# How a block decoder seeds its score banks with masks: sixteen 32x32 tile matmuls a group, or four full ones

## The chip, the cores and the metric

The kernel runs on one core of a Trainium2 chip. The metric is the time of one launch in device microseconds, as the median of several executions. Beside it stands one profiled execution, from which every row below is taken.

## The reference, cut to what matters

Two decoder layers on x of 16 batches, 112 rows, 256 columns. Each layer is attention, attention to a second sequence, and a feed-forward block. The change touches three of these blocks, which share one piece of code. All three are self- or windowed attention with 16 heads of width 16 over 112 rows, each with a mask:

```python
# layer 0, in the feed-forward block (16 batches)
scores = jnp.einsum('bhqd,bhkd->bhqk', q, k) * HD ** (-0.5)
scores = jnp.where(causal[None, None], scores, -jnp.inf)
attn = jax.nn.softmax(scores, axis=-1)
...
# layer 1, self-attention (16 batches): the same, causal, with low-rank q, k, v
...
# layer 1, attention to the context (16 batches): keys q_pos - 64 .. q_pos
scores = jnp.where(mask, -jnp.inf, scores)
m = jnp.max(scores, axis=-1, keepdims=True)
e = jnp.exp(scores - m)
probs = e / e.sum(-1)
```

So there are 48 batch steps of masked softmax attention: n = 0 to 15 and n = 16 to 31 with the causal mask, n = 32 to 47 with a band of 65 keys.

## The kernel before, in words

Each engine runs its own program, written out by hand and ordered by semaphores. The attention of the 48 steps is a software pipeline, the function `attention` in each engine's block: n = 0 to 15 is run in one call (stage C, about 567 to 715 us of the profile), n = 16 to 47 in another (stage D, n = 16 to 31, about 1030 to 1166 us, and stage E, n = 32 to 47, about 1166 to 1312 us). Between them lies a mixture of experts. In loop step g TensorE does, in this order:

1. The masked scores of batch g (L959 to L972). Four PSUM banks (2 to 5) hold 4 heads each, 112 queries x 448. Each bank is first seeded with the mask, by `masked`, and then 32-row tile matmuls add q.k on top (L969). The banks are seeded in two pairs, each behind the exponential of one half of the batch before (`W["ex"]`).
2. Weighted values of batch g-2 (L982), the projections and transposes of other batches (L878, L320, L1010).
3. The transposed scores of batch g-1 (L1018 to L1034): the transposed mask by `masked` again, then minus the row maxima by a product of a row of ones with three bf16 parts of the maxima (L1026), then k.q (L1031). ScalarE takes exp of the four banks (L1495) into `c_pT`, which the weighted values read.
4. The maxima parts of batch g turned into rows (L1038), the first projection of batch g+3 (L320), transposes of batches g-2 and g+4 (L313).

VectorE reduces the scores of batch g to their row maxima (L1856), splits them into three parts (`three_parts`, L1804 and L1808). TensorE transposes these (L1038), ScalarE copies them to `c_nT` (L1500), and SyncE moves them from `c_nT` to where TensorE reads them (`maxima`, L529 to L533, four copies), which TensorE waits for with `W["mr"]` ahead of the transposed mask.

`masked(bank, kind)` issues four matmuls, each of 32 input rows and 32 (the last 16) output rows by 448 columns. For the four banks that is 16, one at each of the 16 tile positions of the array: row group by bank, column group by slice of queries. The masks in that layout, `blocks_all`, come as bf16 in the constants, by one copy of SyncE (L509).

`keep_busy` (L703) issues full 112x112 matmuls of 448 bf16 columns with no other purpose than to keep TensorE running.

In the records every f32 matmul is two instructions, every bf16 matmul one.

Of the kernel before, what the change touches and what calls it, by code (L numbers as in the profile page):

```python
# [25 lines left out]
BF16 = mybir.dt.bfloat16  # L26
# [6 lines left out]
P = 128  # L33
# [16 lines left out]
SLOT = 32  # L50
# [30 lines left out]
C_END = C_BANT + S  # L81
C_BLOCKS = 8 * S
C_SMALL = SLOT // 2
C_WORDS = C_BLOCKS + C_SMALL + S // 2


def bf16_words(a):

    return (a.astype(np.float32).view(np.uint32) >> 16).astype(np.uint16).view(np.float32)


def constants():

    c = np.zeros((P, C_END + C_WORDS), np.float32)
    c[:, C_ID:C_ID + P] = np.eye(P, dtype=np.float32)
    r = np.arange(S)
    c[:S, C_TRI:C_TRI + S] = r[:, None] <= r[None, :]
    c[:S, C_CAUSAL:C_CAUSAL + S] = np.where(r[None, :] <= r[:, None], 0, -BIG)
    c[:S, C_BAND:C_BAND + S] = np.where((r[None, :] <= r[:, None]) & (r[None, :] >= r[:, None] - WINDOW), 0, -BIG)
    p = np.arange(P)  # L100
    c[:, C_BM:C_BM + 8] = p[:, None] // HD == np.arange(8)[None, :]
    half = HD // 2
    freqs = (1.0 / 10000.0 ** (np.arange(half, dtype=np.float32) / half)).astype(np.float32)
    ang = r.astype(np.float32)[:, None] * freqs[None, :]
    c[:S, C_COS:C_COS + HD] = np.tile(np.cos(ang), (1, 2))
    c[:S, C_SIN:C_SIN + HD] = np.concatenate([-np.sin(ang), np.sin(ang)], 1)
    e = np.arange(4)
    c[:, C_LT:C_LT + 16] = (e[None, :] < e[:, None]).reshape(1, 16)
    c[:, C_HALF:C_HALF + 2] = ((p[:, None] // SLOT) % 2 == np.arange(2)[None, :]) * D ** -0.5
    c[:, C_PAR:C_PAR + 2] = ((p[:, None] // HD) % 2 == np.arange(2)[None, :]) * HD ** -0.5  # L110
    c[:S, C_CAUT:C_CAUT + S] = c[:S, C_CAUSAL:C_CAUSAL + S].T
    c[:S, C_BANT:C_BANT + S] = c[:S, C_BAND:C_BAND + S].T
    blocks = np.zeros((P, 4, 4, S), np.float32)
    for kind, col in enumerate((C_CAUSAL, C_BAND, C_CAUT, C_BANT)):
        for i in range(4):
            blocks[SLOT * i:SLOT * i + SLOT, kind] = c[:, col:col + S].reshape(4, SLOT, S).transpose(1, 0, 2)
    c[:, C_END:C_END + C_BLOCKS] = bf16_words(blocks.reshape(P, 16 * S))
    c[:, C_END + C_BLOCKS:C_END + C_BLOCKS + C_SMALL] = bf16_words(np.tile(np.eye(SLOT, dtype=np.float32), (4, 1)))
    c[:, C_END + C_BLOCKS + C_SMALL:] = bf16_words(np.ones((P, S), np.float32))
    return c  # L120
# [66 lines left out]
def decoder_kernel(nc, T, out):  # L187
    ctx = ExitStack()
    with ctx:
# [25 lines left out]
        ident_b = sb("ident_b", [S, S], BF16)  # L215
        masks_b = sb("masks_b", [S, 1, 4 * S], BF16)

# [47 lines left out]
        ld = sems("ld", "x0 x id cst bias a0 a1 a2 a3 bo wx mask c1 c2 gate e0 e1 e2 e3 d4 e5 b5 f6 pk")  # L265
        pre = sems("pre", "masks bias1 ctx2 pad scale m1 av rowbias scratch tern enc kn bx b6 cv")

# [120 lines left out]
        c_junk = take(S, D)  # L388
        row_maxima = take(P, 2 * S).bitcast(BF16)
        m_low = top[0]  # L390
        c_cT = [take(P, S) for _ in range(4)]
        blocks_all = room[:, 8064:8064 + C_WORDS]
        mask_block = blocks_all[:, 0:C_BLOCKS].bitcast(BF16).rearrange("p (t j s) -> p t j s", t=4, j=4)
        small_ident = blocks_all[:, C_BLOCKS:C_BLOCKS + C_SMALL].bitcast(BF16)
        ones_b = blocks_all[:, C_BLOCKS + C_SMALL:C_WORDS].bitcast(BF16)
        e_ctx = [room[:, i * KT * S:(i + 1) * KT * S].rearrange("p (k s) -> p k s", k=KT) for i in range(4)]
# [36 lines left out]
        def _(sp):  # L433
# [74 lines left out]
            sp.wait_ge(pre["ctx2"].sem, 1)  # L508
            sp.dma_start(blocks_all, T["consts"][:, C_END:C_END + C_WORDS]).then_inc(ld["mask"].sem, 16)  # L509
            for n in range(2, 4):  # L510
# [18 lines left out]
            def maxima(n):  # L529

                sp.wait_ge(W["nte"].sem, W["nte"].at(n + 1))
                for j in range(4):
                    sp.dma_start(row_maxima[SLOT * j:SLOT * j + 3, :], c_nT[12 * j:12 * j + 12, :]).then_inc(W["mr"].sem, 16)  # L533

# [58 lines left out]
        def _(pe):  # L593
# [342 lines left out]

            def masked(bank, kind):

                o = SLOT * bank
                for j in range(4):  # L940
                    n = min(SLOT, S - SLOT * j)
                    rows = pb[2 + bank][SLOT * j:SLOT * j + n, 0:4 * S].rearrange("p (h s) -> p h s", h=4)
                    T3.matmul(rows, small_ident[o:o + SLOT, 0:n], mask_block[o:o + SLOT, kind, j, :].unsqueeze(1).to_broadcast([SLOT, 4, S]),  # L943
                              start=True, stop=False, tile_position=(o, SLOT * j))

            def attention(lo, hi, first, last_step):
# [3 lines left out]
                for g in range(first, last_step):  # L950
# [8 lines left out]
                    if live(g):  # L959
                        pe.wait_ge(W["qe"].sem, W["qe"].at(g + 1))  # L960
                        for j in range(4):
                            if j % 2 == 0:
                                pe.wait_ge(W["ex"].sem, W["ex"].at(2 * (g - 1) - 1 + j // 2))
                            masked(j, g // (2 * B))
                        for k in range(KT):
# [52 lines left out]
                    if live(g - 1):  # L1018
                        n = g - 1
                        pe.wait_ge(W["mr"].sem, W["mr"].at(64 * (n + 1)))  # L1020
                        for j in range(4):
                            if j % 2 == 0:
                                pe.wait_ge(W["nb"].sem, W["nb"].at(2 * min(g + 1, hi) - 1 + j // 2))
                            masked(j, 2 + n // (2 * B))
                        for j in range(4):
                            T3.matmul(pb[2 + j][0:S, 0:4 * S], ones_b[SLOT * j:SLOT * j + 3, :],  # L1026
                                      row_maxima[SLOT * j:SLOT * j + 3, :], start=False, stop=False)
                        for k in range(KT):
# [38 lines left out]
            pe.wait_ge(pre["masks"].sem, 1)  # L1067
            pe.wait_ge(ld["mask"].sem, 32)
            attention(0, B, -2, B + 3)


# [113 lines left out]
        def _(pool):  # L1185
# [44 lines left out]
            pool.wait_ge(ld["cst"].sem, 16)  # L1230

            def phase_b(b, u, half):
                if on(b - 1):
                    spread_values(b - 1, 1 - u, half - 1 + u)
                if on(b + 2):
                    ln_rstd(Bs, b + 2, 2)
                if isinstance(b, int) and b == 0:
                    pool.wait_ge(A["xu"].sem, A["xu"].at(B))
                    g_.memset(area[:, B_OWN:B_OWN + 2 * QUAD * SCP], 1.0).then_inc(pre["ctx2"].sem, 1)
# [55 lines left out]
            pool.wait_ge(pre["cv"].sem, 2)  # L1295
            for g in range(B - 5, 3 * B + 6):
                if on(g - 4 - 2 * B):
                    n = g - 4 - 2 * B
# [26 lines left out]
        def _(act):  # L1325
# [106 lines left out]
            def attention(lo, hi, first, last_step):  # L1432
# [3 lines left out]
                for g in range(first, last_step):  # L1436
# [60 lines left out]
                    if live(g):  # L1497
                        act.wait_ge(W["nt"].sem, W["nt"].at(g + 1))
                        act.wait_ge(W["mr"].sem, W["mr"].at(64 * g))
                        a_.activation(c_nT, pb[6][0:3 * H, 0:S], ACT.Copy).then_inc(W["nte"].sem, 1)  # L1500
# [68 lines left out]
        def _(dve):  # L1569
# [3 lines left out]
            v_.memset(minus_round[:, :], -ROUND).then_inc(pre["m1"].sem, 1)  # L1573
            v_.memset(plus_round[:, :], ROUND).then_inc(pre["m1"].sem, 1)
            v_.memset(a_one, 0.0).then_inc(pre["av"].sem, 1)
            dve.wait_ge(pre["av"].sem, 1)
# [36 lines left out]
            def phase_a(p):  # L1613
# [83 lines left out]
                if p == 1:  # L1697
                    dve.wait_ge(ld["id"].sem, 16)
                    v_.tensor_copy(ident_b[:, :], cst[0:S, C_ID:C_ID + S])
                    last = v_.tensor_copy(masks_b[:, 0, :].rearrange("q (j s) -> q j s", j=4),  # L1700
                                          cst[0:S, C_CAUSAL:C_CAUSAL + S].unsqueeze(1).to_broadcast([S, 4, S]))
                    last.then_inc(pre["masks"].sem, 1)
# [90 lines left out]
            def three_parts(n):  # L1793

                dve.wait_ge(W["nb"].sem, W["nb"].at(2 * (n + 1)))
                dve.wait_ge(W["nt"].sem, W["nt"].at(n))
                def heads(t):
                    return t.rearrange("s (j h) -> s j h", j=4)

                parts = c_n3.rearrange("s (j r h) -> s r j h", j=4, r=3)  # L1800
                for i in range(2):
                    src = heads(c_nr if i else c_nb)
                    part = parts[:, i]
                    v_.tensor_scalar(part.bitcast(I32), src.bitcast(I32), -65536, None,  # L1804
                                     ALU.bitwise_and).then_inc(W["sp"].sem, 1)
                    dve.wait_ge(W["sp"].sem, W["sp"].at(4 * n + 2 * i + 1))
                    rest = parts[:, 2] if i else heads(c_nr)
                    v_.tensor_tensor(rest, src, part, ALU.subtract).then_inc(W["sp"].sem, 1)  # L1808
# [337 lines left out]
```

## Time and profile before

| | |
|---|---|
| median of 3 executions | 1337.41 us (1335.46 to 1342.54) |
| the profiled execution | 1337.41 us, of which the profile's span is 1335.3 us |
| TensorE matmul busy | 1273.5 us, 95% of the span, 14081 instructions |
| VectorE, ScalarE, GpSimd busy | 55%, 38%, 21% of the span |
| TensorE in the chain that ended last | 85% |
| mean granted TensorE clock | 0.980 of full |

The first three rows say that the median and the profiled execution agree, and that 2.1 us lie outside the span. Busy time is a union over overlapping instructions. Since matmuls overlap, what a group of them costs is read from the start of its first to the start of the next group's first, and not from the duration in the row.

### The profile page before, as it was taken

What the parts mean: (1) busy time and instruction counts of PE and PEld (TensorE: products, weight loads), DVE (VectorE), ACT (ScalarE), POOL (GpSimd) and SP (SyncE); (2) the same over time, 40 slices, a digit from 0 to 9 for tenths busy, and PEclk for the clock granted to TensorE, in tenths of its full rate; (3) what the DMA queues carried; (4) which work ended last, traced back from release to release, by engine and by line L of the source; (5) the groups of instructions that cost most, each with busy time, mean ns of one, the idle gap of its engine ahead of it and who ended that gap; (6) DMA issues with size and microseconds to landing.
All of it is one profiled execution on the core that took longest, in us unless ns stands there. A gap on an engine that the chain in (4) does not pass through costs nothing.

```text
span 1335.3 us, 34816 instructions
## 1 busy us (share of the span) xinstructions
PE 1273.5 (95%) x14081; PEld 978.3 (73%) x14081; DVE 736.9 (55%) x1730; ACT 506.6 (38%) x1074; POOL 282.2 (21%) x382
## 2 busy tenths in 40 slices
PE   7999999999999999789999999999999899999995
PEld 6778877765666666556667889999998677777764
DVE  5666666655666666368855312111112566789985
ACT  2111111111555565346656332323331444444444
POOL 2000000102112111388853000000000100234431
PEclk9999999997999999989999999999999999999998
DMA  7212210113232220012210200000000000000001
GB/s 221 60 44 56 45 28 23 30 32 56 62 66 58 57 68 14 6 30 83 70 28 12 59 1 0 0 3 0 0 0 0 3 7 4 14 18 18 18 7 56
DMA packets 48478, 45.34 MB, mean 34 GB/s; under 512 B 15408, under 2 KB 44896, under 8 KB 48336
## 3 DMA queue, kind: packets, MB, share of 16 engines
q1 hardware_dynamic: 48336, 43.33, 12.7%
q8 instruction: 104, 1.70, 0.5%
q14 instruction: 38, 0.31, 0.1%
HBM read 39.44 MB, written 2.78 MB: 32 GB/s over the span
## 4 chain that ended last, share of the span: by engine, by line
PE 85%; issue 4%; DVE 3%; DMA 2%; ACT 2%; SPq 2%; POOL 2%; DVEq 0%; ACTq 0%; POOLq 0%
PE banks L320 48%; PE banks L810 5%; PE banks L969 3%; PE banks L788 3%; PE banks L982 3%; PE banks L826 3%; PE banks L1031 3%; PE banks L313 3%; PE banks L943 2%; PE banks L655 2%; PE banks L613 2%; PE banks L1010 2%; DMA room<-Y_room 2%; SPq L497 1%; ACT area L1495 1%
## 5 line engine op out<-in xcount | busy, mean ns | idle before, releaser
L1747 DVE TENSOR_REDUCE Y_room<-banks 112x2 f32<-112x750 f32 x128 | 114.3, 936 | 48.2 <-PE banks L788 46.2
L1856 DVE TENSOR_REDUCE area<-banks 112x8 f32<-112x896 f32 x96 | 100.2, 1085 | 55.8 <-PE banks L969 55.8
L1495 ACT ACTIVATE area<-banks 112x896 f32<-112x896 f32 x96 | 82.7, 914 | 109.9 <-PE banks L1031 109.9
L320 PE MATMUL banks<-room,area 128*112 128x256 f32 (+1 forms) x384 | 120.3, 464 | 3.2 <-issue 2.9
L1998 DVE SCALAR_TENSOR_TENSOR X<-banks,area,X 128x192 f32 (+1 forms) x56 | 23.3, 418 | 165.0 <-PE banks L320 165.0
L1391 ACT ACTIVATE area<-banks,Y_room 125x896 f32<-125x896 f32 x96 | 92.4, 1004 | 53.1 <-issue 26.6
L1544 ACT ACTIVATE room<-banks 128x256 f32<-128x256 f32 x123 | 47.1, 383 | 166.1 <-PE banks L320 166.0
L320 PE MATMUL banks<-area,room 128*128 128x224 f32 x512 | 102.4, 359 | 0.6 <-ACT area L1343 0.6
L320 PE MATMUL banks<-room,l 128*128 128x256 f32 x448 | 99.4, 379 | 0.0
L320 PEld LDWEIGHTS banks<-area,room 128*128 128x128 f32 x512 | 96.9, 192 | 3.0 <-ACT area L1343 1.0
L320 PEld LDWEIGHTS banks<-room,area 128*112 128x112 f32 x384 | 67.7, 181 | 40.4 <-issue 27.3
L299 POOL TENSOR_TENSOR rstd<-mv,kcol 112x1 f32<-112x1 f32 x32 | 6.1, 190 | 423.0 <-DVE mv L1585 423.0
L320 PEld LDWEIGHTS banks<-room,l 128*128 128x128 f32 x448 | 84.9, 190 | 12.3 <-issue 0.8
L810 PE MATMUL banks<-room,area 64*125 64x224 f32 x768 | 90.9, 372 | 2.9 <-DMA room<-Y_room 2.3
L1262 POOL TENSOR_TENSOR area<-area,kcol 112x32 f32<-112x32 f32 x16 | 87.2, 5450 | 1.3
L1332 ACT ACTIVATE area<-area,minus_one 128x448 f32<-128x448 f32 x64 | 42.8, 668 | 114.7 <-DVE area L1628 114.7
L810 PEld LDWEIGHTS banks<-room,area 64*125 64x125 f32 x768 | 68.2, 187 | 23.5 <-DMA room<-Y_room 11.8
L313 PE MATMUL banks<-cst,area 112*128 112x112 f32 x416 | 64.9, 269 | 17.1 <-DVE area L308 7.7
L313 PEld LDWEIGHTS banks<-cst,area 112*128 112x128 f32 x416 | 47.6, 144 | 42.7 <-issue 36.5
L788 PE MATMUL banks<-area,room 18*112 18x375 f32 x512 | 64.1, 541 | 1.8 <-ACT area L1391 1.2
L1628 DVE TENSOR_TENSOR area<-banks,bqk 128x448 f32<-128x448 f32 x64 | 39.9, 624 | 44.8 <-PE banks L320 38.9
L1293 POOL MEMSET area<- 112x16 f32 x1 | 0.1, 128 | 289.6 <-DVE X L1998 289.6
(234 smaller groups left out, 2456.0 us busy)
## 6 DMA issues: line engine op xcount, KB each, us to landing
area<-den_scratch SPq DMA_DIRECT2D x32, 224.0 KB, 3.8
Y_room<-in_ctx SPq DMA_DIRECT2D x16, 375.0 KB
area<-in_ctxT SPq DMA_DIRECT2D x64, 93.8 KB
area<-area SPq DMA_DIRECT2D x192, 2.6 KB
l<-in_l SPq DMA_DIRECT2D x2, 1024.0 KB, 5.2
room<-in_ctxT SPq DMA_DIRECT2D x16, 112.0 KB, 2.1
out<-X SPq DMA_DIRECT2D x16, 112.0 KB, 1.9
X<-in_x SPq DMA_DIRECT2D x1, 1568.0 KB, 16.9
```

Source lines behind the costliest of these rows:

```text
L313: last = nc.tensor.transpose(dst[:, k * parts:(k + 1) * parts], src[:, k * P:(k + 1) * P], ident[0:parts, 0:parts])
L320: last = nc.tensor.matmul(dst, a, w, start=(k == 0), stop=(k == len(lhs) - 1))
L788: last = T3.matmul(pb[2 * x + r % 2][0:S, 0:SC], b_q[w][o:o + HD + 2, k, r % 2, :], b_ctx[w][o:o + HD + 2, k, 0:SC], start=True, stop=True)
L810: last = T3.matmul(pb[2 * x + e][0:KC, 2 * i * S:2 * (i + 1) * S], b_ctx[w][o:o + 2 * SLOT, k, c * KC:(c + 1) * KC], b_q[w][o:o + 2 * SLOT ...
L826: last = T3.matmul(pb[6][32 * j:32 * j + 17, t * S:(t + 1) * S], b_cv[v][:, c, 4 * t + j, :], b_pT[g][:, c, j % 2, n * S:(n + 1) * S], sta ...
L1262: g_.tensor_tensor(c_r[n % 2], c_r[n % 2], kcol[:, 0, :], ALU.pow).then_inc(W["r"].sem, 1)
L1332: a_.activation(a_e[:, g % 2, :], a_z[:, g % 2, :], ACT.Exp, bias=minus_one[:, :]).then_inc(A["ex"].sem, 1)
L1391: a_.activation(b_pT[g][:, c, :, :], banks[0:KC, 2 * x:2 * x + 2, 0:QN], ACT.Exp, bias=b_bias[v][:, c:c + 1]).then_inc(Bs["ex"].sem, 1)
L1495: a_.activation(c_pT[:, i * 8 * S:(i + 1) * 8 * S].rearrange("p (j n) -> p j n", j=2), banks[0:S, 2 + 2 * i:4 + 2 * i, 0:4 * S], ACT.Exp). ...
L1544: a_.activation(dst[:, m, :], src, ACT.Gelu).then_inc(M["ev"].sem, 1)
L1747: v_.tensor_reduce(b_nb[u][:, 4 * a + k:4 * a + k + H + 1:H], banks[0:S, 2 * x:2 * x + 2, 0:SC], AX_X, ALU.max, negate=True).then_inc(Bs[" ...
L1856: v_.tensor_reduce(c_nb[:, 8 * i:8 * i + 8].rearrange("q (j n) -> q j n", j=2), banks[0:S, 2 + 2 * i:4 + 2 * i, 0:4 * S].rearrange("q j (n ...
```

## The change: the masks of the attention banks by full matmuls

A bank is seeded by one matmul in place of four. For the scores it is the 112x112 identity times the mask repeated for 4 heads (`ident_b` by `masks_b`, 448 columns). For the transposed scores the stationary operand `ident_ones` has 115 rows, the identity and three rows of ones, and the moving operand `mask_top` has the transposed mask in rows 0 to 111 and the three parts of the row maxima in rows 112 to 114, so that mask and maxima come in with one matmul a bank. The maxima go to `mask_top` in one copy in place of four, and `three_parts` writes them part by part. The two `mask_top` buffers are filled by GpSimd (one in phase B at b = 15, one at g = 16), the other operands by VectorE. The prepared blocks are no longer among the constants, nor copied.

```diff
-            sp.dma_start(blocks_all, T["consts"][:, C_END:C_END + C_WORDS]).then_inc(ld["mask"].sem, 16)
...
             def maxima(n):
                 sp.wait_ge(W["nte"].sem, W["nte"].at(n + 1))
-                for j in range(4):
-                    sp.dma_start(row_maxima[SLOT * j:SLOT * j + 3, :], c_nT[12 * j:12 * j + 12, :]).then_inc(W["mr"].sem, 16)
+                sp.dma_start(mask_top[n // (2 * B)][S:S + 3, :], c_nT[:, :]).then_inc(W["mr"].sem, 16)
...
-            def masked(bank, kind):
-
-                o = SLOT * bank
-                for j in range(4):
-                    n = min(SLOT, S - SLOT * j)
-                    rows = pb[2 + bank][SLOT * j:SLOT * j + n, 0:4 * S].rearrange("p (h s) -> p h s", h=4)
-                    T3.matmul(rows, small_ident[o:o + SLOT, 0:n], mask_block[o:o + SLOT, kind, j, :].unsqueeze(1).to_broadcast([SLOT, 4, S]),
-                              start=True, stop=False, tile_position=(o, SLOT * j))
...
                             if j % 2 == 0:
                                 pe.wait_ge(W["ex"].sem, W["ex"].at(2 * (g - 1) - 1 + j // 2))
-                            masked(j, g // (2 * B))
+                            T3.matmul(pb[2 + j][0:S, 0:4 * S], ident_b[:, :], masks_b[:, g // (2 * B), :],
+                                      start=True, stop=False)
...
-                        pe.wait_ge(W["mr"].sem, W["mr"].at(64 * (n + 1)))
+                        pe.wait_ge(W["mr"].sem, W["mr"].at(16 * (n + 1)))
+                        if n == 2 * B:
+                            pe.wait_ge(pre["top"].sem, 2)
                         for j in range(4):
                             if j % 2 == 0:
                                 pe.wait_ge(W["nb"].sem, W["nb"].at(2 * min(g + 1, hi) - 1 + j // 2))
-                            masked(j, 2 + n // (2 * B))
-                        for j in range(4):
-                            T3.matmul(pb[2 + j][0:S, 0:4 * S], ones_b[SLOT * j:SLOT * j + 3, :],
-                                      row_maxima[SLOT * j:SLOT * j + 3, :], start=False, stop=False)
+                            T3.matmul(pb[2 + j][0:S, 0:4 * S], ident_ones[:, :],
+                                      mask_top[n // (2 * B)][:, j * 4 * S:(j + 1) * 4 * S], start=True, stop=False)
...
-            pe.wait_ge(ld["mask"].sem, 32)
+            pe.wait_ge(pre["top"].sem, 1)
             attention(0, B, -2, B + 3)
...
+            def transposed_mask(i, c):
+
+                g_.tensor_tensor(mask_top[i][0:S, :].rearrange("p (j s) -> p j s", j=H),
+                                 cst[0:S, c:c + S].unsqueeze(1).to_broadcast([S, H, S]),
+                                 cst[0:S, C_LT:C_LT + 1].unsqueeze(1).to_broadcast([S, H, S]),
+                                 ALU.add).then_inc(pre["top"].sem, 1)
+
             def phase_b(b, u, half):
+                if isinstance(b, int) and b == B - 1:
+                    transposed_mask(0, C_CAUT)
...
             for g in range(B - 5, 3 * B + 6):
+                if g == B:
+                    transposed_mask(1, C_BANT)
...
+            v_.memset(ident_ones[96:S + 3, :], 1.0).then_inc(pre["ones"].sem, 1)
...
                     v_.tensor_copy(ident_b[:, :], cst[0:S, C_ID:C_ID + S])
-                    last = v_.tensor_copy(masks_b[:, 0, :].rearrange("q (j s) -> q j s", j=4),
-                                          cst[0:S, C_CAUSAL:C_CAUSAL + S].unsqueeze(1).to_broadcast([S, 4, S]))
+                    dve.wait_ge(pre["ones"].sem, 1)
+                    v_.tensor_copy(ident_ones[0:S, :], cst[0:S, C_ID:C_ID + S])
+                    for i, c in enumerate((C_CAUSAL, C_BAND)):
+                        last = v_.tensor_copy(masks_b[:, i, :].rearrange("q (j s) -> q j s", j=4),
+                                              cst[0:S, c:c + S].unsqueeze(1).to_broadcast([S, 4, S]))
```

## Rows read from the trace of the kernel before

**Rows 1.** The page, chain that ended last, share of the span by engine
```profile
PE 85%; issue 4%; DVE 3%; DMA 2%; ACT 2%; SPq 2%; POOL 2%; DVEq 0%; ACTq 0%; POOLq 0%
```

**Rows 2.** Windows in stages D and E: stretch, its us, busy us (instructions), clock, DMA, GB/s
```profile
1050.00:1150.00 100.00, 94.50 (x1685) 70.00 (x1677) 61.97 (x169) 48.49 (x119) 10.26 (x26) 1.00 0.03 6
1170.00:1290.00 120.00, 118.93 (x2018) 90.57 (x2017) 109.41 (x301) 54.77 (x124) 50.62 (x80) 1.00 0.07 16
```

**Rows 3.** Timeline of stage C, one step: start us, us, engine, line, operation [idle before]
```profile
631.69 0.40 PE L943 MATMUL banks<-room 32*32 32x448 bf16 x16
632.03 1.05 PE L969 MATMUL banks<-area 32*112 32x112 f32 x32
...
636.39 0.40 PE L943 MATMUL banks<-room 32*32 32x448 bf16 x16
636.72 0.40 PE L1026 MATMUL banks<-area,room 3*112 3x448 bf16 x4
636.95 0.93 PE L1031 MATMUL banks<-area 32*112 32x224 f32 x16
...
640.12 0.40 PE L943 MATMUL banks<-room 32*32 32x448 bf16 x16
```

**Rows 4.** Timeline ahead of stage C: the filler of full matmuls
```profile
556.82 2.81 PE L703 MATMUL banks<-masks_b,ident_b 112*112 112x448 bf16 x14
559.47 1.88 PE L320 MATMUL banks<-wqk,area 128*112 128x512 f32 x4
```

**Rows 5.** Timeline of stage D: the score masks of one step
```profile
1106.57 0.38 PE L943 MATMUL banks<-room 32*32 32x448 bf16 x8
1107.29 0.38 PE L943 MATMUL banks<-room 32*32 32x448 bf16 x8 [0.34 <-ACT area L1495]
1107.59 1.05 PE L969 MATMUL banks<-area 32*112 32x112 f32 x32
```

**Rows 6.** Timeline: first score-mask group (unsplit), last score-mask group (second half)
```profile
568.95 0.41 PE L943 MATMUL banks<-room 32*32 32x448 bf16 x16
...
1295.60 0.38 PE L943 MATMUL banks<-room 32*32 32x448 bf16 x8 [0.34 <-ACT area L1495]
```

**Rows 7.** Timeline: four full transposes ahead of row tiles, and ahead of full products
```profile
73.35 0.55 PE L313 MATMUL banks<-cst,area 112*128 112x112 f32 x4
73.83 1.04 PE L655 MATMUL banks<-area 64*112 64x112 f32 x16
...
583.79 0.60 PE L313 MATMUL banks<-cst,area 112*128 112x112 f32 x4
584.23 1.03 PE L320 MATMUL banks<-wv,area 128*112 128x256 f32 x4
```

**Rows 8.** Timeline: maxima copies issued, and transposed masks that waited for them
```profile
631.41 2.94 SPq L533 DMA_DIRECT2D area<-area  x4
...
707.47 2.92 SPq L533 DMA_DIRECT2D area<-area  x4
...
711.48 0.41 PE L943 MATMUL banks<-room 32*32 32x448 bf16 x16 [1.17 <-DMA area<-area]
...
1045.17 0.41 PE L943 MATMUL banks<-room 32*32 32x448 bf16 x16 [0.92 <-DMA area<-area]
...
1307.61 0.41 PE L943 MATMUL banks<-room 32*32 32x448 bf16 x16 [1.47 <-DMA area<-area]
```

**Rows 9.** GpSimd: nearest group by line; timeline where the fills would stand
```profile
L1207 POOL TENSOR_TENSOR area<-Y_room,cst 125x768 f32<-125x768 f32 x8 | 11.7, 1466 | 0.0
...
512.76 0.19 POOL L1205 TENSOR_TENSOR Y_room<-Y_room,cst 125x3 f32<-125x3 f32 x1 [10.50 <-PE banks L826]
...
1041.71 0.19 POOL L1247 TENSOR_TENSOR rstd<-mv,kcol 112x1 f32<-112x1 f32 x1 [6.14 <-DVE mv L1912]
```

**Rows 10.** Timeline of VectorE in phase A: the mask's copy
```profile
76.09 0.39 DVE L1700 CAST masks_b<-cst 112x448 bf16<-112x448 f32 x1
```

**Rows 11.** Windows: a stretch behind waits near the end, columns as in Rows 2
```profile
1311.00:1316.00 5.00, 5.00 (x44) 3.95 (x44) 0.85 (x3) 1.23 (x3) 0.00 (x0) 0.50 0.00 0
```

More of the change, by code:

```diff
@@ L81 @@
 C_END = C_BANT + S
[L82 to L89, printed above, removed]
 def constants():
-    c = np.zeros((P, C_END + C_WORDS), np.float32)
+    c = np.zeros((P, C_END), np.float32)
     c[:, C_ID:C_ID + P] = np.eye(P, dtype=np.float32)
@@ L112, in constants @@
     c[:S, C_BANT:C_BANT + S] = c[:S, C_BAND:C_BAND + S].T
[L113 to L119, printed above, removed]
     return c
@@ L215, in decoder_kernel @@
         ident_b = sb("ident_b", [S, S], BF16)
-        masks_b = sb("masks_b", [S, 1, 4 * S], BF16)
+        masks_b = sb("masks_b", [S, 2, 4 * S], BF16)
+        ident_ones = sb("ident_ones", [S + 3, S], BF16)
         def xb_(b, lo=0, hi=D):
@@ L265, in decoder_kernel @@
         ld = sems("ld", "x0 x id cst bias a0 a1 a2 a3 bo wx mask c1 c2 gate e0 e1 e2 e3 d4 e5 b5 f6 pk")
-        pre = sems("pre", "masks bias1 ctx2 pad scale m1 av rowbias scratch tern enc kn bx b6 cv")
+        pre = sems("pre", "ones top masks bias1 ctx2 pad scale m1 av rowbias scratch tern enc kn bx b6 cv")
         A = sems("A", "mv pc xn xb xt xte pg pj ex ph sg sm ds nd chain den rd sc bc nm wd xu")
@@ L388, in decoder_kernel @@
         c_junk = take(S, D)
-        row_maxima = take(P, 2 * S).bitcast(BF16)
         m_low = top[0]
         c_cT = [take(P, S) for _ in range(4)]
[L392 to L395, printed above, removed]
+        mask_top = [room[0:S + 3, 8064:8064 + H * S // 2].bitcast(BF16), take(S + 3, H * S // 2).bitcast(BF16)]
         e_ctx = [room[:, i * KT * S:(i + 1) * KT * S].rearrange("p (k s) -> p k s", k=KT) for i in range(4)]
@@ L1498, in attention @@
                         act.wait_ge(W["nt"].sem, W["nt"].at(g + 1))
-                        act.wait_ge(W["mr"].sem, W["mr"].at(64 * g))
+                        act.wait_ge(W["mr"].sem, W["mr"].at(16 * g))
                         a_.activation(c_nT, pb[6][0:3 * H, 0:S], ACT.Copy).then_inc(W["nte"].sem, 1)
@@ L1796, in three_parts @@
                 dve.wait_ge(W["nt"].sem, W["nt"].at(n))
-                def heads(t):
-                    return t.rearrange("s (j h) -> s j h", j=4)
-                parts = c_n3.rearrange("s (j r h) -> s r j h", j=4, r=3)
                 for i in range(2):
-                    src = heads(c_nr if i else c_nb)
-                    part = parts[:, i]
+                    src = c_nr if i else c_nb
+                    part = c_n3[:, i * H:(i + 1) * H]
                     v_.tensor_scalar(part.bitcast(I32), src.bitcast(I32), -65536, None,
@@ L1806, in three_parts @@
                     dve.wait_ge(W["sp"].sem, W["sp"].at(4 * n + 2 * i + 1))
-                    rest = parts[:, 2] if i else heads(c_nr)
+                    rest = c_n3[:, 2 * H:3 * H] if i else c_nr
                     v_.tensor_tensor(rest, src, part, ALU.subtract).then_inc(W["sp"].sem, 1)
```

## Prediction

> **What bounds the kernel.** I read the chain that ended last first. The reader is to see there that TensorE holds 85% of it and DMA 2% [rows 1]. The change is only in the 48 attention steps, so the second view is the windows. In stage E TensorE is busy 118.93 of 120 us, in stage D 94.50 of 100 [rows 2]. The third is the timeline of a step. In stage C a step is 8.43 us (631.69 to 640.12), and no idle time stands before its mask groups [rows 3]. In stages C and E, then, TensorE time is kernel time. In stage D each step has 0.34 us of idle TensorE, in the middle of the score masks, behind ScalarE's exp [rows 5]. What counts everywhere is the distance between starts, since the durations of overlapping matmuls cover each other.
>
> **The score masks.** Removed are 16 tile matmuls, which all lie beside each other: 0.34 us from the first to the first L969 (631.69 to 632.03) [rows 3]. Added are four full matmuls of 112x112 by 448 bf16 columns. The filler is the same instruction in shape and type: 14 of them take 2.65 us from start to next start, 0.189 us each [rows 4]. They don't overlap, so four take 0.757 us. The difference is +0.42 us.
>
> How often is it on the path? 32 of the 48 groups stand unsplit (the first at 568.95), 16 are split in two halves by the wait for exp (the last second half at 1295.60) [rows 6]. At 568.95 TensorE runs fillers next and then waits for other engines, so that one is hidden: 31 x 0.42 = 13.0 us. In a split group the first pair has 0.72 us until the second may start (1106.57 to 1107.29) and needs 0.38, so it is hidden. The second takes 0.31 now (1107.29 to 1107.59) and 0.38 then [rows 5]: 16 x 0.07 = 1.1 us. Were the exp wait gone, these would cost 0.42 each too, 5.6 us more, but nothing in the change makes exp earlier.
>
> **The transposed masks.** Removed are 16 tiles (636.39 to 636.72) and the four maxima products (to 636.95), 0.56 to 0.57 us together [rows 3]. Added are four full matmuls of 115 rows. No row has 115 rows, and the nearest, 112, gives 0.757 us. The difference is +0.19 us. Their end releases exp also in stage D, where exp and the masks behind it set the step, so it counts in all stages: 47 x 0.19 = 8.8 us. The first group of all is split by a wait for VectorE and may give 0.2 us back. Its bound below is that nothing is hidden in them and nothing comes back; above, the next paragraph.
>
> **Leaving one tile mode for another.** A full matmul of the filler lasts 0.35 us (2.81 less 13 x 0.189) [rows 4], and the union of the 16 tiles is 0.40, so these start within 0.05 us. One stream later, at 0.24, the next group could start, but it starts at 0.33 to 0.34 [rows 3]. Leaving the small tiles thus costs about 0.1 us. After the change this exit is gone, but the full masks are followed by row tiles. The nearest row for that are four full transposes: 0.48 us until row tiles start, 0.44 until a full product starts [rows 7]. So the way from full matmuls to tiles costs 0.04. It is paid ahead of the masks now and would be paid behind them then, and I take 0. The bound above is an exit of 0.1 us with 0.04 saved at the entry: 0.06 x 94 groups = +5.6 us. The bound below is the saved entry alone: 0.04 x 94 = -3.8 us.
>
> **The copies of the maxima.** Four issues take 2.94 us on SyncE, one takes a quarter of it [rows 8]. In the steady step this is hidden: issued at 631.41, and with the last landing some 4.0 us later (707.47 to 711.48), they are there at 635.4, and the masks start at 636.39 [rows 3, 8]. So 1.0 us of slack turns into more. Three transposed masks do wait for them, 1.17, 0.92 and 1.47 us [rows 8]. One copy lands up to 3 x 0.73 = 2.2 us earlier and removes all three waits. At 1045.17 ScalarE is next to be late, at 1307.61 VectorE's clipping for the last block, so I credit 1.17 + 0.75 + 1.25 = 3.2 us. Bounds are 0 (48 short rows in one copy could land no sooner than four copies of 12) and 3.6. Behind SyncE's maxima stand expert weights and context loads, which only move ahead.
>
> **Filling the buffers.** GpSimd writes 1792 columns twice. Its nearest row does 768 in 1.466 us, 1.9 ns a column, so 3.4 us each; I allow 5. The first stands where GpSimd idles 10.5 us, the second where it idles 6.1 [rows 9]. Cost 0. If a fill took 10 us, the second would make `rstd_of(21)` some 4 us late, and VectorE's normalisation and TensorE's transposes would follow. VectorE gets a second mask copy of 0.39 us and a smaller copy of the identity in phase A [rows 10], while TensorE works through a run of projections that it has started. Cost 0, or at most 0.8 (two of 0.39) without that cover. The removed constants copy runs in phase B, long before its use, and the regrouped `three_parts` has the same sizes: 0.
>
> **The sum.** 13.0 + 1.1 + 8.8 - 0.2 - 3.2 = +19.5 us. The profiled execution took 1337.41 us, 2.1 of them outside the span, and is itself the median. The forecast is 1357 us, slower by 1.5%.
>
> **The rivals.**
> - *TensorE's small print (drain).* Full matmuls ahead of row tiles pay the whole 0.1 us exit, or the 115 rows stream more slowly. For it speaks the exit after the 16 tiles, against it the 0.04 behind the transposes [rows 3, 7]. +5.6: 1363 us. The Trainium skill, TensorEngine Tiling (Array Packing), Key Properties, says that a change of tiling mode, not a mere change of tile, drains TensorE. By that rule every way from full masks to row tiles would pay like the exit of the small tiles, which is this rival's 1363 us; the trace agrees behind the 16 tiles (0.1 us) and barely behind the transposes (0.04).
> - *The clock.* Behind the waits near the end the granted clock is 0.50 for 5 us [rows 11], its lower level of 1.2 GHz. With the DMA wait of 1.47 gone and the masks filling more of each exp wait, TensorE may keep 2.4 GHz there, and at the end of stage C. Half of these 5 us, and 1.5 as my allowance for the end of stage C: -4, 1353 us. Against it: the other idle stretches remain.
> - *Hidden masks.* TensorE isn't the bound of a step, so that the score masks disappear in other engines' waits: 1.1 + 8.8 - 3.4 = +6.5, 1344 us, just within 0.5%. For it is stage D only; against it 118.93 of 120 us [rows 2].
> - *The copies decide (the other side).* The landing of the fourth copy, and not TensorE's queue, holds each transposed mask, in all 48 steps. Then up to 2.2 us a step come back. It makes the kernel faster by over 0.5% from (22.7 + 6.7)/48 = 0.61 us a step on, and at 1.0 us a step gives 1337.4 + 22.7 - 48 = 1312 us. Against it are the 1.0 us of slack in the steady step and only three waits named [rows 3, 8].
> - *The fill is slow.* GpSimd at three times my price: +4, 1361 us.
>
> **How the numbers follow.** 0.5% (6.7 us) is about what a measurement of this kernel can tell from no change. Chances: my sum 0.50, the drain 0.18, the clock 0.17, the slow fill 0.06, all slower by over 0.5%; hidden masks 0.05, of which most is "same"; the copies 0.03; the rest unnamed. Slower 0.92, same 0.05, faster 0.03. The range takes in the clock with part of the saved entry below (1350) and the drain with no credit for the copies above (1357 + 5.6 + 3.2, 1366).
>
> **What would show it.** In the changed profile a mask group is four full matmuls, 0.75 to 0.82 us to the next group's start, and TensorE has 1344 instructions fewer. Steps of stages C and E grow from 8.43 us (E: about as long) by 0.6, of stage D by 0.26, with 0.34 us of idle time before the second pair still there. The three waits for the maxima are gone, and `rstd_of` waits on GpSimd as before. I am wrong if full matmuls in different banks overlap each other, if the steps grow by less than 0.4 us in stage E, or if something other than TensorE turns out to set them.

## The result and the profile after

The changed kernel takes 1358.54 us (median of 4, 1357.12 to 1361.69), the kernel before 1336.8 in the same comparison. The ratio is 1.0155, 95% interval 1.0125 to 1.0185: slower by about 1.6%, where 1.5% (1357 us) was forecast. The profiled execution has a span of 1358.1 us, 22.8 more than before. That sum comes out of terms of which several were not as priced, so it is worth taking apart.

The chain and the windows of the changed kernel first, in the columns of [rows 1, 2]. The chain has TensorE at 86% (85% before) and GpSimd at 2%, as before, and the stretch of stage E has no idle TensorE. TensorE has 1344 instructions fewer (12737 against 14081), as forecast.

```profile
PE 86%; issue 4%; DVE 3%; POOL 2%; ACT 2%; DMA 2%; SPq 1%; DVEq 0%; ACTq 0%; POOLq 0%
```
```profile
1060.00:1150.00 90.00, 86.81 (x1153) 62.63 (x1152) 52.23 (x146) 41.58 (x103) 7.37 (x20) 1.00 0.02 4
1185.00:1295.00 110.00, 110.00 (x1338) 83.93 (x1336) 92.88 (x255) 47.69 (x108) 42.96 (x69) 1.00 0.06 14
```

Now one step of stage C, which answers to [rows 3]. L998 is the transposed mask with the maxima, L1003 the k.q tiles behind it, L935 the score mask, L941 the q.k tiles. PEld is the weight loads.

```profile
643.53 0.92 PE L935 MATMUL banks<-masks_b,ident_b 112*112 112x448 bf16 x4
644.38 1.05 PE L941 MATMUL banks<-area 32*112 32x112 f32 x32
...
648.65 0.92 PE L998 MATMUL banks<-room,ident_ones 115*112 115x448 bf16 x4
649.50 0.67 PEld L1003 LDWEIGHTS banks<-area 32*112 32x112 f32 x16 [0.34 <-issue]
649.50 1.03 PE L1003 MATMUL banks<-area 32*112 32x224 f32 x16
650.45 0.28 PE L1010 MATMUL banks<-cst,area 112*48 112x112 f32 x1
...
652.67 0.92 PE L935 MATMUL banks<-masks_b,ident_b 112*112 112x448 bf16 x4
```

The step is 9.14 us (643.53 to 652.67) in place of 8.43, so 0.71 more, where 0.6 was forecast. In stage E the steps grow by the same 0.71, from 8.66 to 9.37 us. A full group holds TensorE for 0.85 us to the next start, above the 0.75 to 0.82 that the prediction gave as a sign of being right. And the tiles of L1003 take 0.95 us to L1010, where those of the kernel before took 0.85 or 0.86. The groups by line say the same over the whole span: 49.2 us here against 44.5, which is 0.10 us a group. First the changed kernel, then the one before.

```profile
L1003 PE MATMUL banks<-area 32*112 32x224 f32 x768 | 49.2, 370 | 0.0
```
```profile
L1031 PE MATMUL banks<-area 32*112 32x224 f32 x768 | 44.5, 347 | 0.0
```

In the kernel before, weight loads for these tiles begin 0.05 us behind the maxima products' start, under their stream, as its timeline shows. In the changed kernel they begin with the tiles themselves, at 649.50, after the weight loader had stood 0.34 us.

```profile
645.15 0.40 PE L1026 MATMUL banks<-area,room 3*112 3x448 bf16 x4
645.20 0.75 PEld L1031 LDWEIGHTS banks<-area 32*112 32x112 f32 x16
645.39 0.93 PE L1031 MATMUL banks<-area 32*112 32x224 f32 x16
646.24 0.28 PE L1038 MATMUL banks<-cst,area 112*48 112x112 f32 x1
```

In stage D, in place of [rows 5]:

```profile
1091.20 0.56 PE L935 MATMUL banks<-masks_b,ident_b 112*112 112x448 bf16 x2
1091.92 0.59 PE L935 MATMUL banks<-masks_b,ident_b 112*112 112x448 bf16 x2 [0.16 <-ACT area L1478]
1092.44 1.05 PE L941 MATMUL banks<-area 32*112 32x112 f32 x32
...
1100.09 0.56 PE L935 MATMUL banks<-masks_b,ident_b 112*112 112x448 bf16 x2
```

The first pair is hidden, as forecast. The second holds TensorE for 0.52 us, not 0.38. The idle time before it is 0.16 us and not 0.34 as forecast: the first pair now fills part of that wait. The step is 8.89 us, 0.5 more than 8.39 before (0.26 was forecast).

The waits for the maxima copies at the ends of stages C and E [rows 8] are gone. The same places in the changed kernel have no idle time before them; in stage D, at the third place, VectorE's maxima hold the second pair for 0.32 us instead.

```profile
717.35 0.92 PE L998 MATMUL banks<-room,ident_ones 115*112 115x448 bf16 x4
...
1052.99 0.59 PE L998 MATMUL banks<-room,ident_ones 115*112 115x448 bf16 x2 [0.32 <-DVE area L1839]
...
1332.10 0.92 PE L998 MATMUL banks<-area,ident_ones 115*112 115x448 bf16 x4
```

GpSimd fills a buffer in 3.17 us, both times in its idle stretch. Behind the second it still waits 4.38 us for VectorE, in place of 6.14 [rows 9].

```profile
1041.78 3.17 POOL L1206 TENSOR_TENSOR area<-cst 112x1792 bf16<-112x1792 f32 x1
1049.34 0.19 POOL L1228 TENSOR_TENSOR rstd<-mv,kcol 112x1 f32<-112x1 f32 x1 [4.38 <-DVE mv L1895]
```

Last the clock, in windows with the clock third from the end. First the changed kernel, at the start of stage C, at the end of stage C, and near the end of the kernel. Then the kernel before at the first two places; the third is [rows 11], at 0.50.

```profile
565.00:570.00 5.00, 4.06 (x11) 1.92 (x12) 2.67 (x8) 1.32 (x4) 4.42 (x3) 0.66 0.01 3
698.00:704.00 6.00, 6.00 (x94) 4.72 (x98) 3.98 (x10) 2.25 (x7) 1.50 (x1) 1.00 0.02 5
1334.00:1340.00 6.00, 4.06 (x53) 3.01 (x53) 3.10 (x12) 3.39 (x6) 1.44 (x3) 1.00 0.01 3
```
```profile
575.00:582.00 7.00, 5.77 (x14) 2.61 (x15) 4.76 (x13) 1.38 (x4) 6.57 (x5) 0.55 0.01 2
698.00:704.00 6.00, 5.84 (x84) 4.65 (x84) 3.43 (x8) 1.42 (x6) 0.00 (x0) 0.72 0.02 5
```

The two last stretches at the lower level are gone. By the clock they had cost some 1.7 us (0.28 x 6) and 2.5 us (0.50 x 5). The first is shorter.

### The profile page after: what moved, and what is told of

Read it like the earlier page. It is cut to its first block, busy times and chain, and to the rows that moved or that the text cites. A ratio compares the mean times of both kernels' runs of the same rounds, so it can differ in the third digit from the quotient of the medians.

```text
span 1358.1 us, 31988 instructions
## 1 busy us (share of the span) xinstructions
PE 1301.9 (96%) x12737; PEld 996.8 (73%) x12737; DVE 738.9 (54%) x1733; ACT 506.6 (37%) x1074; POOL 288.4 (21%) x384
## 4 chain that ended last, share of the span: by engine, by line
PE 86%; issue 4%; DVE 3%; POOL 2%; ACT 2%; DMA 2%; SPq 1%; DVEq 0%; ACTq 0%; POOLq 0%
PE banks L306 47%; PE banks L790 5%; PE banks L1003 3%; PE banks L941 3%; PE banks L768 3%; PE banks L954 3%; PE banks L806 3%; PE banks L299 3%; PE banks L998 3%; PE banks L935 2%; PE banks L635 2%; PE banks L593 2%; PE banks L982 2%; ACT area L1478 1%; DMA room<-Y_room 1%
```

## The experiments

The theory after the result: the score masks and the transposed masks cost separately what their groups show, going from full matmuls to row tiles costs about 0.1 us, the row tiles of the transposed scores lose a further 0.1, and the copies and the clock give some back.

**Only the score masks full.** In the kernel before:

```diff
-                            masked(j, g // (2 * B))
+                            T3.matmul(pb[2 + j][0:S, 0:4 * S], ident_b[:, :], masks_b[:, g // (2 * B), :],
+                                      start=True, stop=False)
```

> The kernel before with the score masks alone made full matmuls; transposed masks, maxima products and the four copies stay. Theory, from the profile after (an unsplit full group takes 0.85 us to the next group's start, the second pair of a split one 0.51, and 0.04 is saved at the entry): 31 x (0.85 - 0.34 - 0.04) + 16 x (0.51 - 0.31) = +17.8 us, and what the clock gives back, up to 4 us. The prediction's own prices give +14.1. Rival, that the score masks hide in other waits: under +3.

Measured: 1351.46 us against 1336.39, ratio 1.0113 (1.0087 to 1.0139), +15 us. Its timeline in stage C:

```profile
641.59 0.55 PE L313 MATMUL banks<-cst,area 112*128 112x112 f32 x4
641.98 0.92 PE L964 MATMUL banks<-masks_b,ident_b 112*112 112x448 bf16 x4
642.83 1.05 PE L970 MATMUL banks<-area 32*112 32x112 f32 x32
...
650.83 0.92 PE L964 MATMUL banks<-masks_b,ident_b 112*112 112x448 bf16 x4
```

The step is 8.85 us, +0.42: exactly the price in the prediction, but by two errors. The group is 0.85 us and not 0.757. Yet the way in from the transposes is 0.39 us (641.59 to 641.98), where it was 0.48 ahead of small tiles, so 0.09 is saved and not 0.04. The trace of the kernel before had that 0.39 already. The 0.44 of [rows 7] is of transposes that stand behind row tiles themselves; behind full products it is this:

```profile
1318.12 0.55 PE L313 MATMUL banks<-cst,l 112*128 112x112 f32 x4
1318.51 0.60 PE L320 MATMUL banks<-tern,l 128*112 128x256 bf16 x4
```

Exit and entry cancel for an unsplit group. In a split group the second pair stands behind a wait, so nothing is saved at its entry. It pays 0.21 us: 0.07 as forecast, 0.09 for the exit, and 0.05 more that full masks take behind a wait (the run with four copies has such groups: 0.90 us for four in place of 0.85). The sum 31 x 0.42 + 16 x 0.21 is 16.4 us, against 15 measured. Hidden masks, the rival with under 3 us, are out.

**Only the transposed masks full.** The changed kernel with `masked` for the scores, over a block table for two masks:

```diff
-                            T3.matmul(pb[2 + j][0:S, 0:4 * S], ident_b[:, :], masks_b[:, g // (2 * B), :],
-                                      start=True, stop=False)
+                            masked(j, g // (2 * B))
```

> The changed kernel with its score masks put back to 16 tiles; the transposed masks stay full and the maxima come in one copy. Against the kernel before, theory: 47 x (0.85 - 0.57 - 0.04) = +11.3, less about 3 for the copies, +8. The prediction's prices give 8.8 - 0.2 - 3.2 = +5.4. Rival, that the two edits need each other: this run and the one before don't add up to the +22 of the whole change.

Measured: 1346.62 us against 1336.39, ratio 1.0073 (1.0049 to 1.0098), +10 us.

```profile
640.89 0.41 PE L941 MATMUL banks<-room 32*32 32x448 bf16 x16
...
645.49 0.92 PE L1024 MATMUL banks<-room,ident_ones 115*112 115x448 bf16 x4
646.34 1.03 PE L1029 MATMUL banks<-area 32*112 32x224 f32 x16
647.30 0.28 PE L1036 MATMUL banks<-cst,area 112*48 112x112 f32 x1
...
649.61 0.41 PE L941 MATMUL banks<-room 32*32 32x448 bf16 x16
```

The step is 8.72 us, +0.29. Here exit and entry cancel too, which gives the +0.19 of the prediction, and the missing 0.10 is in the tiles behind (646.34 to 647.30, 0.96 us). 47 x 0.29 = 13.6, less the copies' 3, is 10.6. The two halves add up within the noise, 15 + 10 against the 22 of the whole, with intervals of about 3.5 us each.

**Four copies again in the changed kernel.**

```diff
-                sp.dma_start(mask_top[n // (2 * B)][S:S + 3, :], c_nT[:, :]).then_inc(W["mr"].sem, 16)
+                for j in range(4):
+                    sp.dma_start(mask_top[n // (2 * B)][S:S + 3, j * 4 * S:(j + 1) * 4 * S], c_nT[12 * j:12 * j + 12, :]).then_inc(W["mr"].sem, 16)
```

> The changed kernel with the maxima moved by four copies again. Prediction: its three waits come back, +3.2 us against the changed kernel (about +25 against the kernel before). Rival, that one copy is worth nothing because other engines are late at these places too: 0. Rival, that the copies matter in every step: over +10. In the profile the transposed masks near the ends of stages C and E wait for a DMA again.

Measured: 1362.36 us, ratio to the kernel before 1.0189 (1.0166 to 1.0212), +26 against +22 for the changed kernel. The two intervals overlap, so the difference of 4 us is not clear of the noise, but the waits are back where they were:

```profile
719.23 0.96 PE L999 MATMUL banks<-room,ident_ones 115*112 115x448 bf16 x4 [1.21 <-DMA room<-area]
...
1335.37 0.96 PE L999 MATMUL banks<-area,ident_ones 115*112 115x448 bf16 x4 [1.47 <-DMA area<-area]
```

Steps in between don't wait for the copies: they are as long as the changed kernel's to 0.01 us. At the third place (1054.16) the masks wait 0.50 us for the copies, but in the changed kernel the second pair waits for VectorE there, so the tiles behind start only 0.2 us later. The profiled execution is 3.3 us longer than the changed kernel's (1361.4 against 1358.1), of which 0.5 us were there before the first of these waits. That leaves 2.8 us for the copies, near the 3.2 of the prediction, and the rival in which the copies decide every step is out.

**Three copies in the kernel before**, one for each bf16 part, with `c_n3` laid out part by part:

```diff
-                for j in range(4):
-                    sp.dma_start(row_maxima[SLOT * j:SLOT * j + 3, :], c_nT[12 * j:12 * j + 12, :]).then_inc(W["mr"].sem, 16)
+                for r in range(3):
+                    sp.dma_start(row_maxima[r:P:SLOT, :], c_nT[H * r:H * r + H, :]).then_inc(W["mr"].sem, 16)
```

> The kernel before with three copies of the maxima in place of four, one per bf16 part, to the same four row groups. Each of the three waits shrinks by one issue, 0.73 us: about -2 us against the kernel before. Rival, that the landing isn't set by the number of issues: 0. It may be the fastest of all kernels here.

Measured: 1335.05 us (12 runs) against 1336.39, ratio 0.9972 (0.9954 to 0.9990). It is the fastest of all kernels here, though the interval ends close to 1. Of the last wait 0.20 us is left of 1.47, so it shrank by more than the one issue of 0.73 that was expected:

```profile
1313.20 0.41 PE L943 MATMUL banks<-room 32*32 32x448 bf16 x16 [0.20 <-DMA area<-area]
```

**Score masks twice in the changed kernel.**

```diff
-                            T3.matmul(pb[2 + j][0:S, 0:4 * S], ident_b[:, :], masks_b[:, g // (2 * B), :],
-                                      start=True, stop=False)
+                            for stop in (True, False):
+                                T3.matmul(pb[2 + j][0:S, 0:4 * S], ident_b[:, :], masks_b[:, g // (2 * B), :],
+                                          start=True, stop=stop)
```

> The changed kernel with each score mask matmul issued twice to its bank (the second overwrites the first, the result is the same). Theory, one stream costs 0.189 us and leaving full matmuls for row tiles is a cost paid once: an unsplit group grows from 0.85 to 0.85 + 4 x 0.189 = 1.61 us to the next group's start. Rival, every full mask matmul carries a share of the 0.09 us beyond four streams (0.213 each): 1.70 us.

```profile
637.96 1.68 PE L936 MATMUL banks<-masks_b,ident_b 112*112 112x448 bf16 x8
639.57 1.05 PE L942 MATMUL banks<-area 32*112 32x112 f32 x32
```

Measured: 1.61 us, and 1389.95 us for the kernel. Four streams more are 0.76 us more, 0.19 each, and 0.09 to 0.10 is paid once a group and not by every matmul.

**Score masks twice in the kernel before** (each bank's four tiles issued twice):

```diff
-                            masked(j, g // (2 * B))
+                            masked(j, g // (2 * B), True)
+                            masked(j, g // (2 * B))
```

> The kernel before with each bank's four score mask tiles issued twice. Theory, the 16 tiles stream beside each other and only their exit is serial: an unsplit group of 32 grows from 0.34 by one stream, to 0.52 or 0.53 us. Rival, the 0.34 us are 16 issues of 0.021 us each: 32 take 0.67 us.

```profile
641.41 0.64 PE L943 MATMUL banks<-room 32*32 32x448 bf16 x32
641.97 1.06 PE L970 MATMUL banks<-area 32*112 32x112 f32 x32
```

Measured: 0.56 us to the next group, and 1346.17 us. 16 tiles more cost 0.22 to 0.23 us, one stream (0.19) and 0.03 to 0.04 that the expectation had not, and not 0.33. The small tiles do run beside each other, and the four full matmuls don't: this is most of the advantage of the kernel before.

**The maxima apart again, behind full masks.** The changed kernel with 112 rows in the mask and four products behind it:

```diff
-                            T3.matmul(pb[2 + j][0:S, 0:4 * S], ident_ones[:, :],
-                                      mask_top[n // (2 * B)][:, j * 4 * S:(j + 1) * 4 * S], start=True, stop=False)
+                            T3.matmul(pb[2 + j][0:S, 0:4 * S], ident_b[:, :],
+                                      mask_top[n // (2 * B)][0:S, j * 4 * S:(j + 1) * 4 * S], start=True, stop=False)
+                        for j in range(4):
+                            T3.matmul(pb[2 + j][0:S, 0:4 * S], ones_t[SLOT * j:SLOT * j + 3, :],
+                                      row_maxima[SLOT * j:SLOT * j + 3, :], start=False, stop=False)
```

> The changed kernel with the transposed masks still full (112 rows), but the maxima added apart again by four row-tile products and four copies. Theory, the row tiles behind a full mask lose 0.10 us since their weight loads can't start under a full matmul's stream, and the products would cover these loads: the k.q tiles take 0.86 us again in place of 0.95, the products add 0.23, in all 0.13 x 47 = +6 and +4 for the copies, about 1368 us. Rival, the 0.95 us come of something else in the changed kernel: the k.q tiles stay at 0.95, about 1373 us.

```profile
643.90 0.92 PE L1000 MATMUL banks<-room,ident_b 112*112 112x448 bf16 x4
644.75 0.40 PE L1003 MATMUL banks<-row_maxima,ones_t 3*112 3x448 bf16 x4
644.98 0.93 PE L1008 MATMUL banks<-area 32*112 32x224 f32 x16
645.84 0.28 PE L1015 MATMUL banks<-cst,area 112*48 112x112 f32 x1
```

The k.q tiles are back at 0.86 us (644.98 to 645.84), with 0.23 for the products, and their weight loads begin at 644.80 again, 0.05 us behind the products' start. The step is 9.28 us (638.78 to 648.06, read at the score masks), 0.13 or 0.14 more than the changed kernel's. That settles where the 0.10 comes from: it is what the tiles lose as the first group in their mode. Whether all of it is the late weight loads, or a part the change of mode itself, no run separates.

The time, 1371.86 us, ratio 1.0239 (1.0209 to 1.027), is 4 us above the 1368 expected. Of these, 1.3 us is the kernel before, which took 1338.14 in this comparison. And the profiled execution is 2.9 us behind the changed kernel's already when stage C begins (568.87 against 565.94, the first transposes behind the fillers), which is no effect of the edit on the steps. So the steps decide here, and not the total.

**More fillers in the kernel before.**

```diff
-                        keep_busy(6, (6, 14, 10)[g + 2])
+                        keep_busy(6, (6, 26, 22)[g + 2])
```

> The kernel before with 24 more filler matmuls ahead of stage C (26 and 22 in place of 14 and 10), which fill the two idle stretches of 2.3 and 2.6 us there. Theory, the low granted clock in the 7 us behind them (0.55) follows this idleness: it stays high, -3 us against the kernel before. Rival, the idleness isn't what brings the low clock, or it falls elsewhere: 0. Rival, the fillers delay a step that waits: slower by up to 1 us.

Measured: 1337.41 us against 1338.14, ratio 0.9995 (0.998 to 1.001): no difference, and the 3 us of the theory didn't come. The stretch at the lower level is now a few us later and shorter (1.7 us lost, 0.34 x 5, in place of some 3.2, 0.45 x 7), though almost nothing is idle from 560 to 575:

```profile
570.00:575.00 5.00, 5.00 (x70) 3.49 (x69) 0.00 (x0) 1.57 (x4) 4.92 (x3) 1.00 0.02 3
575.00:580.00 5.00, 2.74 (x15) 1.70 (x14) 4.75 (x12) 1.19 (x4) 4.13 (x4) 1.00 0.00 0
580.00:585.00 5.00, 5.00 (x57) 2.32 (x56) 2.74 (x10) 1.76 (x5) 4.25 (x4) 0.66 0.16 17
```

TensorE still stands in the 5 us from 575 to 580 (2.74 busy), and the clock falls behind that. Besides, the fillers outlast the first idle stretch: the transposes behind them start at 567.81 in place of 566.53, and 1.2 us of that is still there at the end of stage C. So the run doesn't isolate what a higher clock would be worth there.

## Why the prediction was right

The forecast time is within 2 us of the median. The mechanism that carries the sum is the one forecast: full matmuls one after the other in place of tiles beside each other, in stages where TensorE time is kernel time. That the total came so close is luck in part, since two terms were too small and the clock, which the sum left out, made up for over half of that. The terms, one by one:

- *Full matmuls don't overlap, small tiles do.* Right: 0.189 us a stream, by both doublings.
- *Score masks, unsplit, +0.42.* Right in size, and the step of the run with only the score masks full shows it, though exit and entry are both 0.09 us where the prediction took the difference of the two as 0 and the entry as 0.04. 13.0 us, as forecast.
- *Score masks, split, +0.07.* Wrong: +0.21, since the exit is paid there and no entry is saved. 3.4 us against 1.1.
- *Transposed masks, +0.19.* Wrong: +0.29. This is the term that was mis-sized most, 13.6 us against 8.8. The step that failed is "I take 0" for the change of tile mode. It weighed the ends of the masks alone, and not what the maxima products did besides: they brought the array into row tiles and covered the next tiles' weight loads. The Trainium skill, TensorEngine Tiling (Array Packing), Key Properties, has a change of mode drain the array, and the trace agrees: row tiles start 0.09 us later than a fifth full matmul would, and the weight loader stands 0.34 us ahead of them. Behind the products, in the kernel before, the loads begin 0.05 us after the products' start.
- *The copies, -3.2.* Right within what can be measured: with four copies two waits of 2.7 us together come back. At the third place, where 0.75 was credited, the copies are worth 0.2 in the changed kernel, since VectorE is late there.
- *Fills and VectorE's copies, 0.* Right: 3.17 us in idle stretches.
- *The clock.* It stood as a rival at -4, and it happened together with the rest. Priced by steps the change costs 13.0 + 3.4 + 13.6 - 3.2 = 26.8 us, and the span grew by 22.8. The 4 us between are about the two stretches at the lower level that are gone (4.2 us). From start to start these places give back 1.6 us (stage C, 698.47 to 711.48 before) and 2.1 us (1310.96 to 1323.27 before), beyond masks and waits. The mean granted clock is 0.987 over the changed kernel's six executions and 0.982 over 37 of the kernel before.

So two terms were 7 us too small and the clock gave 4 back. The drain rival and the clock rival, 0.18 and 0.17 in the prediction, both came true in part, in opposite directions; the range took in each alone.

The clock rival gave two reasons, the wait for the copies that goes and the masks that fill more of the waits for exp. The runs speak against the first. In the kernel before, the lower level at the end of stage C begins at 698.47, 13 us ahead of the masks that wait for the copies (711.48). And in the changed kernel with four copies, the waits of 1.21 and 1.47 us are back and the granted clock is still 1.00 at both places (706 to 720 us, and this at the end):

```profile
1330.00:1345.00 15.00, 10.30 (x126) 7.55 (x125) 7.13 (x28) 7.01 (x14) 4.20 (x9) 1.00 0.01 2
```

What goes with the clock is the masks. All six profiled executions with full masks in one or both places have no lower level at these two places. All four with small masks in both (the kernel before, three copies, score masks twice, more fillers) have it at one or both of them. So the higher clock goes with full masks, at either place. Whether it does so through the waits for exp, the rival's second reason, isn't shown: transposed masks alone do it too, and no run changed only the idle time at these places. The cause stays open.

## What to carry to other kernels

Here sixteen 32x32 tiles do the work of four full matmuls in two fifths of the time (0.34 against 0.85 us), so a small constant added to PSUM can be cheaper in tiles even at four times the instructions. Price an edit to a tiled sequence with its neighbours: read the distance between starts before, through and behind it, since a change of tile mode cost about 0.1 us on each side here, and another 0.1 where the next weight loads lost their cover. Take both prices from rows with the same neighbours: the 0.04 for an entry came from comparing transposes behind full products with transposes behind row tiles. Where terms add up to the measured total, check them one by one in the trace; here errors of 7 us and 4 us met.

## What the runs showed of the hardware

Eight full bf16 matmuls of 448 columns take 1.61 us to the next row tiles, four 0.85: 0.19 us each and 0.09 to 0.10 once. Sixteen 32x32 tiles of the same columns take 0.34 us, thirty-two 0.56. The Trainium skill, TensorE: Matmul & The Clock Gate, Part 3, puts the span of n tiles at one matmul's duration and some 4 ns for each further tile; with the 0.35 us of one matmul here that is an estimate of 0.41, and the trace agrees (a union of 0.40 to 0.41 us). The next group, in another mode, started 0.33 to 0.34 us after the first tile and not one stream (0.189) after the last.
